# Ranking beside the last products: batch 0 placed a step later, four comparisons on another engine, later buffers moved

### Which function is being tuned?

```python
def _L0_ffn_ref(hidden_states, w_router, wq, bq, ...):       # T = 1024, D = 1024, B = 4
    k = max(1, int(T * CAPACITY))                            # 128 of 1024 tokens
    scores = jnp.einsum('btd,d->bt', hidden_states, w_router)
    _, idx = jax.lax.top_k(scores, k)
    idx = jnp.sort(idx, axis=-1)
    sel = hidden_states[b, idx]
    ...                                                      # causal attention over the 512 chosen rows, gated MLP
    output = hidden_states.at[b, idx].set(gated.reshape(B, k, D))
    return output
x = x + jnp.tanh(g_xattn[0]) * _L0_xattn_ref(_layernorm(x, axis=-1), ctx_2048)   # both quantised to fp8 blocks, then x @ ctx.T
x = x + jnp.tanh(g_ffn[0]) * _L0_ffn_ref(_layernorm(x, axis=-1), ...)
```

### Which lines change?

The placing of batch 0 goes from step 29 to step 30, its one-hot matrix to the end of step 30, and the products that locate its rows behind the last step. The first staged weights are loaded from step 28 on, slot 0 at steps 28 and 29 and slot 1 at steps 30 and 31, and their high part is rounded earlier in step 30. In the steps before 31 VectorE does one comparison ahead of the low half of x. Units 19, 23, 24 and 25 are compared on POOL, into buffers of their own. The weight buffers move behind the small kept ones, to an address 448 bytes into a page of 1024; so do h_hi and what follows it, and the buffer of ones shrinks from 512 to 128 columns.

```diff
+PAGE, IN_PAGE = 1024, 448
+def to_page(nc, sb, name):
+    short = (IN_PAGE - next_address(nc)) % PAGE
+    if short:
+        sb(name, [P, short // 4])
...
         to_line(nc, sb, "to_line0")
         top = bytes_left(nc)
-        g.weights = WeightStream(nc, st, ctx, D // P, 2 * P)
         g.causal = sb("causal", [P, P], BF16)
...
-        to_line(nc, sb, "to_line1")
+        to_page(nc, sb, "to_page0")
+        g.weights = WeightStream(nc, st, ctx, D // P, 2 * P)
         kept = bytes_left(nc)
-        c.ones = sb("ones_c", [P, T // 2], BF16)
+        c.ones = sb("ones_c", [P, P], BF16)
...
-        POOL_UNITS = ()
+        POOL_UNITS = (19, 23, 24, 25)
...
+        spare_ring = x_ring[0][:, :].bitcast(BF16)
+        pool_marks = {19: spare_x[:, T:2 * T], 23: spare_ring[:, :T], 24: spare_ring[:, T:T + T // 2], 25: spare_ring[:, T + T // 2:2 * T]}
...
# sync: loads
-                    for m, first in ((0, RANKING + 1), (1, RANKING + 5)):
+                    for m, first in ((0, RANKING + 4), (1, RANKING + 6)):
...
-                    if r == RANKING + 3:
+                    if r == TILES - 1:
                         sp.dma_start(c.ln1[:, :], ...)
...
# gpsimd
-                        if on_pool(u):
-                            pool.wait_ge(S["row_copied"], row_needed(u))
-                            pool.wait_ge(S["c_turned"], TILES)
-                            pool.wait_ge(S["x_stats"], TILES)
-                            if u >= 3:
-                                pool.wait_ge(S["counted"], u - 2)
-                            compare(pool, g, u // NT, u % NT, score_rows[u // NT], above[u % 3], 0, T).then_inc(S["compared_pool"], 1)
+                        pool.wait_ge(S["row_copied"], row_needed(u))
+                        pool.wait_ge(S["x_stats"], TILES)
+                        if u != 19:
+                            pool.wait_ge(S["x1_ready"], TILES - 3)
+                        compare(pool, g, u // NT, u % NT, score_rows[u // NT], marks_of(u), 0, T if u < UNITS else T // 2).then_inc(S["compared_pool"], 1)
...
-                    mark_units(units_in(r))
+                    mark_units({TILES - 3: (19,), TILES - 2: (23,), TILES - 1: (24, 25)}.get(r, ()))
...
# vector
+                    if r < TILES - 1:
+                        rank(units_in(r)[:1])
                     if is_tile(r + 1):                  # the low half, a_lo
...
-                    rank(units_in(r)[:1])
-                    if r == TILES - 2:
-                        make_one_hot(dve, g, 0, ps_place[0])
-                    if r == TILES - 1:
+                    if r >= TILES - 1:
+                        rank(units_in(r)[:1])
+                    if r == TILES:
                         read_found(dve, g, 0, ps_facts[0])
-                    if r == TILES:
                         make_one_hot(dve, g, 1, ps_place[0])
...
                     if r == TILES - 2:
                         ...
                         mark_chosen(dve, g, 1)
+                        make_one_hot(dve, g, 0, ps_place[0])
...
# scalar
                     tally(units_in(r - 1)[2:] if r < TILES - 1 else ())
+                    if r == TILES - 2:
+                        for i in range(2):
+                            g.weights.first_hi(act, 0, i)
                     tally(units_in(r)[:1])
...
                     if r == TILES - 2:
                         keep_last(0, ps_row[:, :])
-                        for i in range(2):
-                            g.weights.first_hi(act, 0, i)
...
# tensor
                         if r == TILES:
+                            pe.wait_ge(S["a_lo_ready"], TILES)
+                            locate_rows(pe, g, 0, ps_facts[0], 5)
...
-                                if n == 14 and r == TILES - 3:
-                                    pe.wait_ge(S["row_copied"], 2 * RANKED)
-                                    place_rows(pe, g, 0, ps_place[0])
                                 if n == 14 and r == TILES - 2:
                                     pe.wait_ge(S["row_copied"], 2 * RANKED)
                                     spread_last(0, ps_row)
-                                if n == 26 and r == TILES - 1:
-                                    pe.wait_ge(S["a_lo_ready"], TILES)
-                                    locate_rows(pe, g, 0, ps_facts[0], 5)
+                                    place_rows(pe, g, 0, ps_place[0])
...
# choose_rows, the filling products
-                    keep_clocked(pe, ps_place[:, :], c.after[:, :], c.ones[:, :], n)
+                    keep_clocked(pe, ps_place[:, :].rearrange("p (t k) -> p t k", k=K_SEL), c.after[:, :], c.one_hot[0][:, :4, :], n)
...
-        to_line(nc, sb, "to_line4")
+        to_page(nc, sb, "to_page1")
         g.h_hi, g.h_lo = ...
```

More of the change, by code:

```diff
@@ L372, in on_pool, with marks_of @@
             return u in POOL_UNITS
-        def width_of(u):
-            return T if u < UNITS else T // 2
+        def marks_of(u):
+            return pool_marks[u] if u in pool_marks else above[u % 3][:, :T if u < UNITS else T // 2]
         def row_needed(u):
@@ L599, in rank @@
                                 dve.wait_ge(S["counted"], u - 2)
-                            compare(dve, g, b, c, score_rows[b], above[u % 3], 0, width_of(u)).then_inc(S["compared"], 1)
+                            compare(dve, g, b, c, score_rows[b], marks_of(u), 0, T if u < UNITS else T // 2).then_inc(S["compared"], 1)
                         dve.wait_ge(S["tied"], u)
@@ L701, in tally @@
                             act.wait_ge(S["compared"], u + 1 - sum(p < u for p in POOL_UNITS))
-                        count(act, g, u // NT, u % NT, above[u % 3][:, :width_of(u)]).then_inc(S["counted"], 1)
+                        count(act, g, u // NT, u % NT, marks_of(u)).then_inc(S["counted"], 1)
                 def keep_row(r):
```

### Where does the old version spend its time?

The page is one execution under the profiler, slowest core; times in us unless marked ns, Lnnn a source line. Parts: engine busy times, 40 slices in busy tenths (PEclk is TensorE's granted clock), DMA queues, the critical chain, the costliest instruction groups (busy, mean ns, idle before and its releaser), DMA issues. The chain is left out here.

```text
span 1486.2 us, 19514 instructions
## 1 busy us (share of the span) xinstructions
PE 1352.7 (91%) x6487; PEld 1102.9 (74%) x6487; DVE 957.6 (64%) x1419; ACT 719.8 (48%) x1382; POOL 659.0 (44%) x458
## 2 busy tenths in 40 slices
PE   1299999999998289999999899999999999999997
PEld 0188777778876267777777678888888888888886
DVE  7889999999886777777777442466553265155412
ACT  5889999999775644444433242332231222222210
POOL 3457777677652532222222243334344344343442
PEclk9999999999999699999999999999999999999999
DMA  5657666765452322121111343243333433333331
GB/s 200 210 187 246 245 241 244 254 227 185 156 169 87 114 72 73 54 63 55 55 55 43 114 138 89 57 113 85 100 98 85 112 85 95 102 85 107 90 85 57
DMA packets 179711, 183.28 MB, mean 123 GB/s; under 512 B 6040, under 2 KB 153536, under 8 KB 179648
## 3 DMA queue, kind: packets, MB, share of 16 engines
q1 hardware_dynamic: 177344, 174.11, 37.8%
q0 software_dynamic: 2304, 8.39, 1.6%
HBM read 146.82 MB, written 35.65 MB: 123 GB/s over the span
## 5 line engine op out<-in xcount | busy, mean ns | idle before, releaser
L971 POOL TENSOR_TENSOR w_rest<-w_staged,w_top 128x2048 fp32r<-128x2048 f32 x70 | 323.7, 4624 | 573.4 <-ACT w_top L967 573.4
L967 ACT ACTIVATE w_top<-w_staged 128x2048 fp32r<-128x2048 f32 x70 | 134.0, 1914 | 235.9 <-PE ps_d L1804 125.5
L917 PE MATMUL ps_o<-w_hi,a_hi 128*128 128x512 f32 x512 | 204.9, 400 | 2.8 <-issue 2.7
L917 PE MATMUL ps_o<-w_hi,a_lo 128*128 128x512 f32 x512 | 205.7, 402 | 0.0
L917 PE MATMUL ps_o<-w_lo,a_hi 128*128 128x512 f32 x512 | 201.5, 394 | 0.0
L1777 DVE TENSOR_TENSOR o_lo<-act_t,o_hi 128x512 f32 x32 | 143.7, 4491 | 36.2 <-ACT o_hi L1721 36.2
L917 PEld LDWEIGHTS ps_o<-w_hi,a_hi 128*128 128x128 f32 x512 | 97.6, 191 | 24.1 <-issue 6.1
L917 PEld LDWEIGHTS ps_o<-w_hi,a_lo 128*128 128x128 f32 x512 | 97.2, 190 | 20.3
L917 PEld LDWEIGHTS ps_o<-w_lo,a_hi 128*128 128x128 f32 x512 | 97.5, 190 | 19.6
L1464 PE MATMUL ps_proj<-h_hi,w_top 128*128 128x512 f32 x256 | 106.4, 416 | 3.8 <-DVE w_rot L1386 3.5
L1784 DVE TENSOR_TENSOR x_t<-x_t,ps_d 128x512 f32 x32 | 22.0, 687 | 134.9 <-PE ps_d L1804 134.9
(11 more groups left out here) (315 smaller groups left out, 3106.8 us busy)
## 6 DMA issues: line engine op xcount, KB each, us to landing
x_ring<-in_x_dram SPq DMA_DIRECT2D x32, 512.0 KB, 5.8
x_ahead<-in_x_dram SPq DMA_DIRECT2D x32, 512.0 KB, 3.3
hidden_dram<-x SPq DMA_DIRECT2D x32, 512.0 KB, 4.8
out_dram<-x SPq DMA_DIRECT2D x32, 512.0 KB, 3.6
w_staged<-in_L_ffn_w_gate_dram SPq DMA_DIRECT2D x32, 512.0 KB, 4.3
w_staged<-in_L_ffn_w_up_dram SPq DMA_DIRECT2D x32, 512.0 KB, 5.5
w_staged<-in_L_ffn_w_down_dram SPq DMA_DIRECT2D x32, 512.0 KB, 4.5
c_ahead<-in_ctx_dram SPq DMA_DIRECT2D x26, 512.0 KB, 5.7
```

The source lines that it names most:

```text
L917: last = pe.matmul(ps_o[i][:, cols], left[i][:, k, :], right[w][:, k, cols], start=n % (3 * KB) == 0, stop=n % (3 * KB) == 3 * KB - 1)
L967: act.activation(self.hi[slot][:, :, :], self.staged[slot][:, :, :], ACT.Copy).then_inc(self.hi_ready, 1)
L971: pool.tensor_tensor(self.lo[slot][:, :, :], self.staged[slot][:, :, :], self.hi[slot][:, :, :].bitcast(F32), ALU.subtract).then_inc(self. ...
```

### How long did it take before?

| | |
|---|---|
| median of 3 runs | 1486.55 us (1486.27 to 1488.45) |
| profiled execution: its own time, its span | 1487.87 us, 1486.2 us |
| busy: PE, DVE, ACT, POOL | 91%, 64%, 48%, 44% of the span |
| PE busy, 458.40 to 470.60 us | 12.20 of 12.20 us, granted clock 1.00 |
| PE busy, 470.60 to 486.80 us | 16.20 of 16.20 us, granted clock 1.00 |
| PE busy, 486.80 to 497.60 us | 0.36 of 10.80 us, granted clock 0.74 |
| PE busy, 497.60 to 507.60 us | 2.21 of 10.00 us, granted clock 0.50 |
| PE busy, 507.60 to 522.00 us | 5.54 of 14.40 us, granted clock 0.50 |
| PE busy, 560 to 920 us (attention, projection, start of the MLP) | 337.52 of 360.00 us, granted clock 0.97 |
| PE busy, 920 to 1486 us (MLP) | 556.57 of 566.00 us, granted clock 1.00 |

### Did it help?

The edit saved 1.2% of the run time.

The changed kernel takes 1469.23 us, the median of 4 runs (1467.08 to 1470.98), against 1487.11 us (1486.27 to 1488.45) before: a ratio of 0.9882, interval 0.9869 to 0.9895. That is 17.9 us less, half as much again as the 12 us that the prediction forecast, and only 0.23 us inside the fast end of its range (1469 us). The two profiled spans, 1486.2 and 1468.2 us, differ by 18.0 us.

What follows compares the result with a forecast made beforehand. The prediction took VectorE's backlog to end the stage, with ScalarE's serial counts the next limit; ScalarE's last square near 485.4 us instead of 497.5 gave 12 us, so 1474.5 us, range 1469 to 1481.

Steps and rivals of the forecast that it cites:

- The stall and the slow products behind it: Steps 29 and 30 on TensorE: moving the placing returns 5.9 us plus about 3.2 us, last product some 8 us earlier.
- The stage ends by VectorE's backlog: End of the ranking steps: VectorE reads the last product 9 us late, having idled 9.28 us for the stalled TensorE.
- A comparison ahead of the low half fills VectorE's waits, and four comparisons on POOL unload it by 2.8 us: Ranking steps on VectorE: one comparison placed earlier fills its waits; four moved to POOL take some 2.8 us.
- The earlier weight rounding clears the 4.45 us: Ranking steps: rounding weights earlier on POOL removes VectorE's 4.45 us idle for ScalarE's square.
- The loads at steps 28 and 29 cost 0 to 2 us: Weights loaded at steps 28 and 29 land about when ScalarE wants them, for 0 to 2 us.
- The moved memory changes nothing: Later stages, TensorE busy 556.57 of 566.00 us: no change expected, but half a per cent would be 3 us either way.
- The strongest way to the other side: Later stages: new addresses slow the products' operands by 2.5%, 14 us over 566, eating the gain and giving 1489 us.

### Why was the prediction right, and where it fell short?

The main cause is TensorE's stall in step 29, where the placing of batch 0 waited 5.88 us for a score row that ScalarE had not copied. While TensorE stood, ScalarE waited 7.8 us for the turned x, and VectorE, whose backlog ends the stage, idled 9.28 us for it. With the placing alone moved to step 30 the kernel took 1477.42 us against 1487.16 us, 9.7 us of the 17.9 us, and the stalled step on VectorE (x of tile 28 to x of tile 29) 10.51 us instead of 18.50 us. With the placing alone put back into the changed kernel, the time rose by 5.9 us by the ratios, and that step went from 9.92 us to 17.76 us. About 5 us came from addresses. The rest, 3.6 us of the ranking stretch (from VectorE's x of tile 25 to the start of `choose_rows`: 86.90 us with the placing alone moved, 83.28 us with everything), came from what else was moved, and was not fully taken apart.

Point by point:

- **The stall and the slow products behind it: 5.9 + 3.2 us, some 8 us at TensorE.** Right in kind, a little low: TensorE's last product starts 9.6 us earlier (476.96 us, before 486.58 us). The 3.2 us were for sixteen slow products; thirteen were slow, and the rate was back three products ahead of the turn of x, which makes 2.8 us. Behind the stall products were 0.42 us apart where 0.23 us is normal; the granted clock was 0.50 from 451.7 to 455.0 us and 1.00 from 458.4 us on, so TensorE had gone to its lower level, 1.2 GHz, after standing still. In the Trainium skill, "TensorE: Matmul & The Clock Gate", section "What's actually happening", the low clock is the default and activity lifts it; the traces agree, as the slow products are gone with the wait and come back with it (4.52 us of wait, then products 0.42 us apart).
- **The stage ends by VectorE's backlog, 9 us behind TensorE, and part of it was starved by the same stall.** Right. VectorE's waits for the high half of x went from 12.3 us to 3.9 us with the placing alone moved. The last x was forecast for about 483 us and came at 481.98 us, ScalarE's last square for 485.4 us and came at 484.57 us. The start of the next stage moved by 12.9 us where 12 us were forecast.
- **A comparison ahead of the low half fills VectorE's waits, and four comparisons on POOL unload it by 2.8 us.** This step failed in its cost, which was put at nothing. VectorE was busy 75.53 us in the ranking stretch after and 72.24 us before, although it had seven instructions fewer. The five comparisons placed ahead of the low half took 1.45 to 2.52 us instead of 0.88 us, four of them beside POOL's multiplication and one beside a comparison on POOL: 4.2 us more. Two operations on 8 columns (`chosen`) took 1.17 and 1.01 us instead of 0.17 us beside POOL's weight rounding: 1.8 us more. So the 2.8 us that POOL took over were more than used up. What the comparisons were worth was not measured alone; VectorE's idle time in the stretch fell from 25.1 to 7.8 us, so the stretch got shorter because waits went, and not because work did.
- **The earlier weight rounding clears the 4.45 us.** Right: the wait is 0.76 us after, and 3.9 us where only the placing was moved.
- **The loads at steps 28 and 29 cost 0 to 2 us.** ScalarE waited 0.55 us for them. The other side was overlooked: at steps 25 and 26 they had stood ahead of x tiles, and ScalarE had waited 3.2 us for one. With the loads put back this wait returned (3.6 us the longest), and VectorE's x of tile 28 came 39.37 us into the stretch instead of 36.48 us; at its end 2.0 us of that were left in the trace, and nothing that the times could show.
- **The moved memory changes nothing.** This is the term that was mis-sized, 0 us where 5 us were measured, and it makes nearly all of the difference between the forecast 12 us and the 17.9 us. That the time still fell within the range, by 0.23 us, is owed to its width: the prediction had allowed half a per cent, 3 us either way, for the memory. The page of the kernel before already had the sign, with the MLP's products of one shape at means of 394, 388 and 392 ns by their operands. With all addresses put back the kernel took 1474.22 us, and the MLP's products went from 389 ns back to those three. With the streamed operands alone put back it took 1476.07 us, with the weights alone 1468.41 us.

The strongest way to the other side, that the new addresses slow the same products by 2.5%, named the right place and had the wrong sign: output projection and MLP together took 625.3 us instead of 631.1 us, 0.9% less.

### What carries over to other kernels?

- When an engine that looks late is fed by the one that stalls, follow the chain once round before calling it the limit: removing a wait of 5.9 us on TensorE shortened its step by 8.0 us and the kernel by 9.7 us, as the half-rate products and VectorE's starvation went with it.
- Where work of VectorE is moved in time, look at what POOL does at that moment: comparisons put beside POOL's multiplication took 1.56 to 2.52 us instead of 0.88 us. Read VectorE's busy time of the stretch, and not the list of what it does.
- Where products of one shape show several durations by operand in a part bound by TensorE, try the address of the streamed operand: 64 bytes were worth 5 us here in about 975 us.

### What did the runs show of the hardware?

- The rate of TensorE's 512-column products in fp32r depended on where the streamed operand starts. With h_hi and o_hi 512 bytes into a page of 1024, the three products of a triple took 394, 388 and 392 ns; at 448 bytes, all took 389 ns, and 100 us of the MLP held 443 products instead of 439, at a granted clock of 1.00 in both. The place of the weights (704 or 448 bytes into a page) made no difference. Two places of the streamed operand were tried, so no rule for others follows.
- A comparison of 1024 columns from fp32 to bf16 took 3.29 us on POOL and 0.75 to 0.88 us on VectorE, and 1.56 us on VectorE beside a multiplication of 1.90 us on POOL.
- After TensorE had stood for 4.52 us (placing put back) the granted clock was 0.50 from 448.6 to 451.0 us; after 5.88 us (kernel before) it was 0.50 from 451.7 to 455.0 us.
